# Key copies, token statistics and feed-forward preparation moved between VectorE, ScalarE and GpSimd

### Which function is being tuned?

```python
# x: (16, 128, 256) f32; ctx: (16, 128, 64) f32, keys and values at once
# 32 query heads and 8 key heads of width 8, 4 query heads to a key head; hidden width 1024
def attn(q, k, v):
    scores = einsum('bkgsd,bktd->bkgst', qh, kh) / sqrt(8)
    return einsum('bkgst,bktd->bkgsd', softmax(scores), vh)
def ffn(x):
    hidden = relu(einsum('bsd,hd->bsh', x, sign(up_weight)) * up_scale)
    return einsum('bsh,dh->bsd', hidden, sign(down_weight)) * down_scale * output_scale
x = x + tanh(g_xattn) * attn(layernorm(x), ctx, ctx)
x = x + tanh(g_ffn) * ffn(layernorm(x))
```

### Which lines change?

- The keys of batches 4 to 15: the high part is copied by ScalarE, the two differences are taken by GpSimd, and VectorE only doubles the result. The transposed keys of batches 0 and 1 are copied by ScalarE, one of the query copies of batch 1 by VectorE.
- The token statistics of batches 4 to 11 are taken by ScalarE, with two activations each that accumulate (sum, then sum of squares). Batch 2 is normalised by ScalarE.
- Feed-forward groups: ScalarE normalises the batches (it was GpSimd); the split into two fp16 parts is GpSimd's for the first group and VectorE's for the others; VectorE adds the outputs to the tokens.
- The first group is prepared in turns 7 to 12 (it was 10 to 13), and its transposes are issued in turn 13; the transposes of the weight signs go from turns 8, 9, 12 and 13 to turns 13 and 14. Transposes of the keys are issued a turn later, and later within it.
- The order of `up`, `down` and their ScalarE and VectorE steps in the last three turns changes; block 6 comes one turn sooner.

```diff
@@ sync
             for t in range(-1, B + 1):
...
+                if t == B - 3:
+                    up_signs(0)
+                    tokens(0, 0)
                 if t == B - 2:
-                    tokens(0, 1)
+                    up_signs(1)
+                    down_signs(0)
                 if has(t, 1):
                     shifts(t + 1, 0)
...
-                if -1 <= t <= 4:
-                    keys(t + 3)
-                if t in (8, 9):
-                    up_signs(t - 8)
-                if t in (12, 13):
-                    down_signs(t - 12)
                 if t == B - 3:
-                    tokens(0, 0)
+                    tokens(0, 1)
+                if t == B - 2:
+                    down_signs(1)
+                if 0 <= t <= 5:
+                    keys(t + 2)
@@ gpsimd
-            def apply_batches(n, i0, i1):
...
-            def add_outputs(n, h):
...
+            def rest_of_keys():
+                ks = KROWS[1]
+                pool.wait_ge(kb_hi, 1)
+                nc.gpsimd.tensor_tensor(KR[:, ks, :], CTX[...][:, ks, :], KP[:, ks, 0, 0:D], ALU.subtract).then_inc(kb_r1, 1)
+            def low_keys():
+                ks = KROWS[1]
+                pool.wait_ge(kb_mid, 1)
+                nc.gpsimd.tensor_tensor(KP[:, ks, 0, 2 * D:3 * D], KR[:, ks, :], KP[:, ks, 0, D:2 * D],
+                                        ALU.subtract).then_inc(kb_lo, 1)
@@ scalar
+            def statistics(b):
+                act.wait_ge(ld_x[b // GB + 1], 16)
+                if b > GB:
+                    act.wait_ge(var_ready, b - GB)
+                nc.scalar.activation(JK[:, :], X[:, b, :], ACT.Identity, scale=-1.0 / (16 * E),
+                                     accum_out=NA1[:, b:b + 1]).then_inc(mean_ready, 1)
+                act.wait_ge(mean_ready, b - GB + 1)
+                nc.scalar.activation(JK[:, :], X[:, b, :], ACT.Square, scale=1.0 / 16, bias=NA1[:, b:b + 1],
+                                     accum_out=VR1[:, b:b + 1]).then_inc(var_ready, 1)
+            def apply_batch(n, i):
+                act.wait_ge(nb2_ready, n + 1)
+                if n:
+                    act.wait_ge(xl_ready, n)
+                b = n * GB + i
+                nc.scalar.activation(XN[:, i, :], X[:, b, :], ACT.Identity, bias=NB2[:, b:b + 1],
+                                     scale=RS2[:, b:b + 1]).then_inc(xn_ready, 1)
...
+            stacked_out(1)
+            for b in range(GB, 2 * GB):
+                statistics(b)
+            values()
...
+                    if t in (0, 1) and c in (2, 6):
+                        statistics(2 * GB + 2 * t + c // 6)
+                    if (t, c) in ((10, 5), (11, 1), (11, 5), (12, 1)):
+                        apply_batch(0, {(10, 5): 0, (11, 1): 1, (11, 5): 2, (12, 1): 3}[(t, c)])
...
             for n in range(1, NG):
                 for k in range(HK):
                     hidden(n, k)
+                    if n < NG - 1 and k < 2:
+                        apply_batch(n + 1, 2 * k)
+                        apply_batch(n + 1, 2 * k + 1)
@@ vector
-            high_rest(1)
-            keys_out(0)
...
-                            low_twice(1)
...
+                            twice()
...
             for g in range(HK, NG * HK):
                 hidden_low(g)
-                if g % HK == 1:
+                n, k = g // HK, g % HK
+                if k == 1:
                     for h in range(2):
-                        outputs(g // HK - 1, h)
+                        outputs(n - 1, h)
+                        add_outputs(n - 1, h)
+                if k == 0 and n == 1:
+                    offsets_group(2)
+                if k == 5 and n == 1:
+                    for b in range(3 * GB, B):
+                        norm_batch(b)
+                    aggregate_group(3)
+                if k == 7 and n == 1:
+                    offsets_group(3)
+                if k == 2 and n < NG - 1:
+                    high_group(n + 1)
+                if k == 3 and n < NG - 1:
+                    low_group(n + 1)
@@ tensor
                     if t == B - 2:
-                        if c in (1, 4, 6):
-                            up({1: 0, 4: 1, 6: 2}[c])
-                        if c == 7:
-                            down(0)
+                    if t == B - 2 and c in (1, 3, 5, 7):
+                        up(c // 2)
                     if t == B - 1:
-                        if c in (0, 3, 6):
-                            up(3 + c // 3)
-                        if c in (1, 4, 7):
-                            down(1 + c // 3)
+                        if c in (1, 3, 5):
+                            up(4 + c // 2)
+                        if c in (0, 2, 4, 6, 7):
+                            down({0: 0, 2: 1, 4: 2, 6: 3, 7: 4}[c])
```

More of the change, by code:

```diff
@@ L107, in flamingo_kernel @@
         RS2 = sb("RS2", [128, B], fp32)
+        NB2 = sb("NB2", [128, B], fp32)
+        NA1 = sb("NA1", [128, B], fp32)
+        VR1 = sb("VR1", [128, B], fp32)
+        JK = sb("JK", [128, E], fp32)
         XN = sb("XN", [128, GB, E], fp32)
@@ L143, in flamingo_kernel @@
         k_hi, k_r1, k_mid, k_lo, k_twice = (sem(n) for n in ("k_hi", "k_r1", "k_mid", "k_lo", "k_twice"))
+        kb_hi, kb_r1, kb_mid, kb_lo, kb_twice = (sem(n) for n in ("kb_hi", "kb_r1", "kb_mid", "kb_lo", "kb_twice"))
+        mean_ready, var_ready, nb2_ready = sem("mean_ready"), sem("var_ready"), sem("nb2_ready")
         v_ready = sem("v_ready")
@@ L368, in root_group @@
                 nc.gpsimd.tensor_tensor(RS2[:, r], VE2[:, r], HALF[:, 0:GB], ALU.pow).then_inc(rs2_ready, 1)
-            def apply_batches(n, i0, i1):
[L372 to L377, removed]
             def high_group(n):
-                pool.wait_ge(xn_ready, 2 * n + 2)
-                if n:
-                    pool.wait_ge(xt_ld[0], 16 * n)
+                pool.wait_ge(xn_ready, GB * n + GB)
                 nc.gpsimd.tensor_copy(XH[:, 0, :, :], XN[:, :, :]).then_inc(xh_ready, 1)
@@ L406, in _ @@
                 low_queries(0, slice(16 * r, 16 * r + 16))
+            nc.gpsimd.memset(va[1][:, :, :, 0:16], 0.0).then_inc(v_ready, 1)
+            rest_of_keys()
             inverse_roots(1)
+            nc.gpsimd.memset(va[1][:, :, :, 17 + D:32], 0.0).then_inc(v_ready, 1)
+            low_keys()
             pool.wait_ge(hi_ready, halves_of(1))
             low_queries(1, slice(0, QH))
[L410 to L413, removed]
             for t in range(-1, B + 1):
+                if t == 0:
+                    inverse_roots(2)
                 if has(t, 1):
                     shift_halves(t + 1, 0)
+                if t == -1:
+                    pool.wait_ge(hi_ready, halves_of(2))
+                    low_queries(2, slice(0, QH))
+                    shift_halves(0, 1)
                 if has(t, 4):
                     layer_norm(t + 4, 1 if t + 4 < GB else (t + 4) // GB + 1)
-                if t in (-1, 1, 4):
-                    inverse_roots({-1: 2, 1: 3, 4: 4}[t])
-                if has(t, 4):
                     high_queries(t + 4)
-                if has(t, 1):
+                if t >= 0 and has(t, 1):
                     shift_halves(t + 1, 1)
@@ L443, in _ @@
                     root_group(1)
[L444 to L448, removed]
-            add_attention(B - 1)
[L451 to L459, removed]
+            add_attention(B - 1)
+            root_group(2)
+            root_group(3)
         @block.scalar
@@ L484, in middle, with high_keys @@
             def middle():
-                act.wait_ge(k_r1, 2)
-                nc.scalar.copy(KP[:, KROWS[1], 0, D:2 * D], KR[:, KROWS[1], :]).then_inc(k_mid, 1)
+                act.wait_ge(kb_r1, 1)
+                nc.scalar.copy(KP[:, KROWS[1], 0, D:2 * D], KR[:, KROWS[1], :]).then_inc(kb_mid, 1)
+            def high_keys():
+                act.wait_ge(ld_ctx[1], 16)
+                nc.scalar.copy(KP[:, KROWS[1], 0, 0:D],
+                               CTX[:, :, :].rearrange("p b (j d) -> p (b j) d", d=D)[:, KROWS[1], :]).then_inc(kb_hi, 1)
+            def statistics(b):
[14 more added lines that the diff above has]
+                                     scale=RS2[:, b:b + 1]).then_inc(xn_ready, 1)
             def keys_out(i):
@@ L503, in layer_norm @@
                 act.wait_ge(nb_ready, n + 1)
+                if b == 2:
+                    act.wait_ge(lo_ready, 2)
                 for side in range(2):
@@ L512, in high_queries @@
                 act.wait_ge(q_ready, 2 * b + 2)
+                if b == 2:
+                    act.wait_ge(qtr_done, 2)
                 nc.scalar.copy(QS[b % 2][:, rows, 0, 0:ONE].rearrange("p h (r d) -> p h r d", d=D),
@@ L554, in _ @@
             nc.scalar.activation(TF[:, :], GF[:, :], ACT.Tanh).then_inc(tx_ready, 1)
+            keys_out(0)
+            high_keys()
             act.wait_ge(qtr_done, 2)
@@ L558, in _ @@
             middle()
-            keys_out(1)
             layer_norm(1, 1)
             high_queries(1, slice(0, QH))
```

(154 more changed lines are left out.)

84 lines of the change are left out of this document (34 added, 50 removed).

### What does the profiler show before the change?

The page is one execution under the profiler, slowest core; times in us unless marked ns, Lnnn a source line. Parts: engine busy times, 40 slices in busy tenths (PEclk is TensorE's granted clock), DMA queues, the critical chain, the costliest instruction groups (busy, mean ns, idle before and its releaser), DMA issues.

```text
span 205.6 us, 4182 instructions
## 1 busy us (share of the span) xinstructions
PE 166.5 (81%) x1441; PEld 93.0 (45%) x1441; DVE 164.9 (80%) x343; ACT 129.8 (63%) x227; POOL 144.3 (70%) x238
## 2 busy tenths in 40 slices
PE   5556669898879989868799573999998969989990
PEld 5445344344434454424344331244455636656660
DVE  6989997899999999989999672575868494695644
ACT  2473345777788888968477660766556745767750
POOL 3618998977999899896875981359339999980500
PEclk9995855999999999999999995799999999999997
DMA  4995537768486758694274444000500062061303
GB/s 110 254 355 226 107 77 134 83 131 155 79 154 111 84 104 103 116 130 80 54 107 81 80 79 77 2 3 5 102 0 3 0 128 76 3 153 51 102 3 102
DMA packets 59060, 19.54 MB, mean 95 GB/s; under 512 B 53536, under 2 KB 58784, under 8 KB 59040
## 3 DMA queue, kind: packets, MB, share of 16 engines
q1 hardware_dynamic: 57280, 19.01, 45.4%
q10 hardware_dynamic: 1760, 0.27, 0.8%
HBM read 4.86 MB, written 2.10 MB: 34 GB/s over the span
## 4 chain that ended last, share of the span: by engine, by line
PE 39%; DVE 30%; POOL 9%; issue 7%; DMA 6%; ACT 5%; SPq 3%; ACTq 0%; POOLq 0%; DVEq 0%
DVE NM L722 13%; PE PO L907 8%; PE PSA L952 7%; PE PT L969 5%; PE PT L894 5%; PE PSB L969 5%; DVE HP L692 3%; DMA QT<-MT 3%; POOL XN L375 2%; ACT P L569 2%; PE PO L952 2%; DVE ST L631 2%; PE PX L915 2%; PE PX L952 2%; DMA XT<-XH 2%
## 5 line engine op out<-in xcount | busy, mean ns | idle before, releaser
L569 ACT ACTIVATE P<-PT 128x512 f32<-128x512 f32 x128 | 70.2, 596 | 36.1 <-PE PT L894 34.8
L894 PE MATMUL PT<-QT,KTA 64*128 64x512 f16 x128 | 44.1, 404 | 8.1 <-ACT P L569 5.2
L692 DVE TENSOR_TENSOR HP<-HF,HP 128x512 f16<-128x512 f32 x32 | 32.6, 1032 | 13.8 <-ACT HP L546 13.6
L722 DVE TENSOR_REDUCE NM<-PSA 128x4 f32<-128x512 f32 x64 | 43.0, 672 | 0.0
L722 DVE TENSOR_REDUCE NM<-PSB 128x4 f32<-128x512 f32 x64 | 40.9, 670 | 0.6 <-PE PSB L880 0.6
L907 PE MATMUL PO<-P,VA 128*32 128x512 f32 x256 | 35.8, 632 | 1.2 <-ACT OS L575 1.1
L311 POOL TENSOR_TENSOR QS<-Q,QS 128x768 f16<-128x768 f32 (+1 forms) x17 | 27.4, 1617 | 2.4 <-ACT QS L513 2.3
L894 PEld LDWEIGHTS PT<-QT,KTA 64*128 64x128 bf16 x128 | 11.9, 95 | 36.9 <-ACT P L569 18.1
L880 PE MATMUL PSA<-KTA,QT 64*128 64x128 bf16 x256 | 25.7, 229 | 3.3 <-DVE NM L722 3.3
L880 PE MATMUL PSB<-KTA,QT 64*128 64x128 bf16 x256 | 26.1, 229 | 1.8 <-DVE NM L722 1.6
L952 PE MATMUL PSA<-XT,UT 128*128 128x512 f16 x80 | 21.4, 392 | 3.2 <-issue 3.2
(11 more groups left out here) (97 smaller groups left out, 259.1 us busy)
## 6 DMA issues: line engine op xcount, KB each, us to landing
out<-X SPq DMA_DIRECT2D x8, 256.0 KB, 2.1
X<-in_x SPq DMA_DIRECT2D x3, 512.0 KB, 10.6
UW<-in_L_ffn_up_weight SPq DMA_DIRECT2D x1, 1024.0 KB, 10.2
DW<-in_L_ffn_down_weight SPq DMA_DIRECT2D x1, 1024.0 KB, 9.8
QT<-MT SPq DMA_DIRECT2D x32, 8.0 KB
QT<-QS SPq DMA_TRANSPOSE x28, 3.1
CTX<-in_ctx SPq DMA_DIRECT2D x1, 384.0 KB, 6.0
X<-in_x SPq DMA_DIRECT2D x1, 384.0 KB, 7.0
```

What stands on the lines that cost most here:

```text
L569: nc.scalar.activation(P[t % 2][:, c, :], PT_[c % 2][:, :], ACT.Exp, scale=SCALE).then_inc(exp_done, 1)
L692: nc.vector.tensor_tensor(HP[g % 4][:, 1, :], HF[g % 2][:, :], HP[g % 4][:, 0, :], ALU.subtract).then_inc(hl_ready, 1)
L722: nc.vector.tensor_reduce(NM[b % 2][:, c // 4, c % 2, c // 2 % 2, :], PSU[u % 4].rearrange("p (g t) -> p g t", g=G), AX.X, ALU.max, negate ...
L894: nc.tensor.matmul(PT_[c % 2][:, :], KTA[rows, b, c // 2 * 128:c // 2 * 128 + 128], QT[b % 4][rows, c // 2, :], start=True, stop=True).the ...
```

### What were the times without the change?

| what | value |
|---|---|
| profiled execution | 207.34 us, its span 205.6 us |
| busy TensorE | 166.5 us (81%) |
| busy VectorE | 164.9 us (80%) |
| busy ScalarE | 129.8 us (63%) |
| busy GpSimd | 144.3 us (70%) |
| row maxima, VectorE, 128 of them | 83.9 us, 670 to 672 ns each |
| exponentials, ScalarE, 128 of them | 70.2 us, 596 ns each |
| 128x256 statistics on VectorE in the first 36 us | 414 ns each |
| 128x512 sum of outputs on GpSimd / on VectorE | 1636 / 692 ns each |
| chain that ended last | TensorE 39%, VectorE 30%, GpSimd 9%, issue 7%, DMA 6%, ScalarE 5% |

### What was predicted before the run?

VectorE was taken to bound the start and early turns, TensorE's wait for the first feed-forward group the loop's end, and TensorE stalls beside GpSimd the tail. Gains of 3.5 + 0.5 + 3 + 1.5 = 8.5 us gave 200 us, in 195 to 205.5.

### Did it help?

The kernel now needs 2.7% more time.

The changed kernel takes 214.86 us (median of 4 runs, 211.06 to 216.28) against 208.76 us: slower, with a ratio of 1.027 (95% interval 1.017 to 1.037). The ratio leaves disturbed runs out, so it is a little under the quotient of the medians; the two undisturbed runs of the changed kernel took 211.06 and 213.47 us. The profiled execution took 213.47 us, its span is 211.7 us.

The account below looks back on a forecast made before the run.

Parts of the forecast that it names:

- VectorE work saved at the start: 3.5 us.: Before the first exponentials: about 5 us less VectorE work, ScalarE using free time but perhaps delaying its first exponentials; 3.5 us gained.
- The four statistics of the early turns: 0.5 us gained.: Turn 0: four statistics leave VectorE for ScalarE, where they cost nearly as much as they save; 0.5 us gained.
- The end of the loop: 3 us gained.: From 112 to 127 us: TensorE's wait for the first feed-forward group goes, less weight transposes delaying shifts; 3 us gained.
- The feed-forward tail: 1.5 us gained.: Feed-forward tail: slow fp16 differences go without GpSimd, but bunched VectorE and ScalarE work stalls TensorE; 1.5 us net gained.
- The rival that was stated: Loop: ScalarE becomes the limit, weight transposes delay two shifts and the first `up` 4 us each; about 211 us, slower 0.07.

### Why was the prediction wrong?

The prediction was 200 us, in 195 to 205.5 us; measured were 214.86 us. The main cause, worth 4.8 us by ratio and 6.9 us by medians, is one that it did not have: the change lets GpSimd take the inverse roots of two groups of batches as its last step of turns 3 and 7, and VectorE reads them as its first step of turns 4 and 8. VectorE stood 2.31 and 1.98 us there, and all the row maxima behind it. Putting these roots near the start of the same turns, and nothing else, brought the changed kernel from 214.86 to 207.95 us (ratio to the kernel before from 1.027 to 1.004). Putting only this order into the kernel before took it from 207.84 to 215.06 us. The second cause, 3.1 us by ratio, is the statistics of batches 4 to 11 on ScalarE: with only these back on VectorE the changed kernel took 209.01 us, and with both edits 203.52 us, a ratio of 0.986.

Point by point:

- **The sum listed what each engine has to do, and left out when each handover is made.** The step that failed is the one that took work off the busiest engine as time off the path. The loop was read as a budget per engine; the full diff moves the roots on GpSimd and the step that reads them on VectorE, and the prediction puts this at nothing: no term or rival names it. A wait of 2 us of an in-order engine cost the turn 2.4 us with TensorE's clock up (turns of 8.53 us against 6.1 us beside them) and over 3 us where the clock fell.
- **"VectorE work saved at the start: 3.5 us."** VectorE work saved does bring the start forward, but ScalarE had not the free time that the term counted on. Without the statistics on ScalarE, the first attention output was copied at 35.3 us against 37.7 us before, a gain of 2.4 us. With them it came at 38.9 us, a loss of 1.2 us. The price was feared for the wrong place: four batches took ScalarE from 19.81 to 24.57 us, and its first exponential still started at 25.79 us, sooner than the 27.08 us of the kernel before (24.55 us with both edits). But VectorE stood 2.52 us for the variances, with row maxima behind them. No run moved this one read to a later place, so how much of the loss is the wait and how much ScalarE's work stays open.
- **"The four statistics of the early turns: 0.5 us gained."** Wrong in sign. With the roots taken early, putting just these four (batches 8 to 11) back on VectorE brought 207.95 to 206.03 us (ratio 1.004 to 0.990), and the other four brought it to 203.52 us. The 1.2 us that each took ScalarE between two exponentials was not spare time. The Trainium skill, "Trainium Architecture — The Big Picture", section "The five engines, in one table", calls simple arithmetic what ScalarE is not for, with VectorE up to about three times as fast per element. The traces agree with the direction: 1.24 us on ScalarE against 0.41 + 0.16 = 0.57 us on VectorE for the same 128x256 batch, a factor of 2.2.
- **"The end of the loop: 3 us gained."** A gain there is, in part for another reason. The wait for the first feed-forward group did shrink: from the copy of the attention output of batch 12 to that of 13 the changed kernel took 11.3 us instead of 14.6. From batch 8 to 10 it took 13.0 us instead of 16.2. Of these turns the prediction named only the weight transposes, as a price that leaves them. But around the copy of batch 8 a shift still took 3.70 us on the changed kernel's chain, with no weight transpose issued near it, against 3.92 us before. What left this stretch is VectorE's work for the feed-forward part, and its statistics came back in turns 7 and 8: with both faults removed (the roots early, the statistics on VectorE), batch 6 to 10 took 27.06 us instead of 28.15. Over batch 6 to 13 that kernel gained 4.2 us. The last weight transpose, which landed in 3.04 us, did hold up the first `up`, once.
- **"The feed-forward tail: 1.5 us gained."** Wrong. The slow fp16 differences went away as forecast (mean 1070 to 689 ns, longest 2614 to 694 ns), but from the copy of batch 13 to the end the changed kernel lost 3.1 us, and 3.0 us without the two faults. From 13 to 15 it took 22.1 instead of 19.8 us, with more of the feed-forward part woven in. From the last copy to the end it took 55.8 us instead of 55.0, with 12 matmuls fewer to do, and TensorE stood 9.3 us in it (8.5 before). The normalisation on ScalarE and the sums and splits on VectorE come in bunches: in the chain ScalarE works without a break from 163.67 to 168.70 us, and nearly so from 178.74 to 183.30 us, on hidden blocks and normalisations. That the bunches cause the stalls is read from the chain; no run put a part of the tail back.
- **The rival that was stated** had ScalarE as the limit and the weight transposes before the shifts, at 211 us. It came nearer in time, and half of it was true: ScalarE did cost, but no shift stands on the chain in turns 13 and 14. It would have missed the main cause all the same.

What stayed of the change without its two faults is a gain of 1.4% by ratio, 2.9 us, and 4.3 us by medians, where 8.5 us were forecast. By the profiled spans it is 3.6 us: 2.4 gained at the start, nothing from batch 0 to 6, 4.2 gained from 6 to 13, and 3.0 lost from there to the end.

### What carries over to other kernels?

When a diff moves small instructions, follow each of them from its producer's place to its reader's place in the two in-order streams; a step that makes four numbers can hold up everything behind it. Here it was enough to take the result near the start of the turn before it is read, and not at that turn's end. Work taken off the busiest engine is a gain only if its new engine has a gap at that very point: compare the length of the moved piece with the gaps between the instructions there, not with the engine's share of idle time.

### What did the runs show of the hardware?

- An activation that sums along its row is two instructions on ScalarE: 0.42 or 0.51 us for 128x256, and one of 0.19 us that reads the accumulator. The second starts while the activation still shows as busy, and the two activations of one batch came to 1.24 us with their reads.
- VectorE's difference of an fp32 and an fp16 tile in SBUF (128x512) took at most 694 ns with GpSimd idle. All nine that took over 1 us (1379 to 2614 ns) ran beside a difference or sum of two SBUF tiles on GpSimd. The Trainium skill, "SBUF — State Buffer", section "Who interferes with whom", says that a VectorE instruction with two SBUF inputs contends with a GpSimd instruction that reads SBUF. The trace agrees for these nine. Beside GpSimd's normalisation, which reads one tile from SBUF, eight differences took 681 to 722 ns and one 902 ns; there it was the normalisation that grew, to 1962 ns at most against 1216 to 1229 ns in turn 12, and beside some differences it did not grow either.
- TensorE's granted clock is not the same in two executions of one kernel. In the first profile of the changed kernel it averaged 0.67 from 60 to 65 us and 0.72 from 85 to 90 us, after TensorE had stood 2.05 and 1.40 us for VectorE, and a matmul of 0.39 us took 0.60 us; so it was for part of these stretches at the lower of its two levels, 2.4 and 1.2 GHz. In the second one it was 1.00 in both stretches after waits of the same length. The four runs of the changed kernel spread by 5.2 us (211.06 to 216.28), those with both edits by 1.6 us (202.71 to 204.30).
